# A two-layer graph-attention kernel: reordered rounding, feed-forward and vector work in four of its sixteen attention steps

**Trace summary.** How to read it: one execution, slowest core, us unless ns; L and a number is a source line. 1 busy time by engine, 2 the same in 40 slices (tenths; PEclk the granted TensorE clock), 3 DMA queues, 4 the chain that set the end, 5 groups by cost and what they waited for, 6 DMA issues and landing times.

```text
span 274.4 us, 6095 instructions; the slowest of 8 cores (272.6 to 274.4 us)
## 1 busy us (share of the span) xinstructions
PE 259.0 (94%) x2080; PEld 227.8 (83%) x2080; DVE 180.9 (66%) x608; ACT 158.6 (58%) x480; POOL 151.6 (55%) x182
## 2 busy tenths in 40 slices
PE   2999899999999999999999899999999999999990
PEld 2888677899788799888899788788999988899980
DVE  2548867999988957737596581679565654426664
ACT  3448877998798677484855875598200267530000
POOL 1005745687858685588789877639931346003331
PEclk9999999999999999999999999999999999999997
DMA  6999472003402420600013102314122012000011
GB/s 171 272 173 277 73 184 110 2 4 117 145 15 103 130 45 29 194 12 1 2 42 105 31 1 88 92 51 127 49 57 60 0 57 61 0 0 2 30 45 41
DMA packets 17102, 20.58 MB, mean 75 GB/s; under 512 B 3376, under 2 KB 16304, under 8 KB 17072
## 3 DMA queue, kind: packets, MB, share of 16 engines
q1 hardware_dynamic: 17072, 20.20, 27.1%
HBM read 17.05 MB, written 3.15 MB: 74 GB/s over the span
## 4 chain that ended last, share of the span: by engine, by line
PE 76%; DMA 9%; DVE 7%; ACT 3%; issue 2%; SPq 1%; POOL 0%; POOLq 0%; DVEq 0%
PE bank L631 18%; PE bank L611 18%; PE bank L481 12%; PE bank L577 9%; DMA stage<-in_L_gnn_Wo_dram 6%; PE bank L478 6%; PE bank L547 5%; DMA stage<-in_L_gnn_Wk_dram 3%; PE bank L561 3%; PE bank L523 2%; ACT probs L727 2%; DVE w_slot L867 1%; PE bank L567 1%; DVE row_abs L931 1%; PE bank L534 1%
## 5 line engine op out<-in xcount | busy, mean ns | idle before, releaser
L727 ACT ACTIVATE probs<-scores,neg_max 128x128 f32<-128x128 f32 x160 | 62.1, 393 | 12.1 <-DVE neg_max L922 10.5
L611 PE MATMUL bank<-xT,w_slot 128*128 128x512 f32 x216 | 51.0, 392 | 1.1 <-DVE xT L970 1.1
L1154 POOL TENSOR_TENSOR probs<-probs,weight 128x512 f32<-128x512 f32 x40 | 40.6, 1041 | 16.6 <-DVE weight L943 14.7
L611 PEld LDWEIGHTS bank<-xT,w_slot 128*128 128x128 f32 x216 | 40.1, 188 | 9.7 <-issue 1.7
L922 DVE CUSTOM_DVE_ANT_0 scores<-bank,adj 128x128 f32<-128x128 f32 x160 | 35.0, 285 | 0.5 <-PE bank L523 0.3
L727 ACT ACTIVATION_READ_ACCUMULATOR probs<-scores,neg_max 128x1 f32 x160 | 30.6, 191 | 0.0
L739 ACT ACTIVATE pT<-bank 128x512 f32<-128x512 f32 x40 | 21.0, 589 | 11.0 <-PE bank L547 11.0
L481 PE MATMUL bank<-xT,w_slot 128*128 128x512 f32 x108 | 27.0, 397 | 0.0
L980 DVE TENSOR_TENSOR gT<-bank,gT 128x512 fp32r<-128x512 f32 x24 | 16.2, 689 | 16.1 <-ACT gT L778 15.9
L1200 POOL TENSOR_TENSOR z_scalars<-z_scalars,minus_half 128x1 f32<-128x1 f32 x8 | 6.4, 798 | 33.5 <-DVE z_scalars L995 33.5
L481 PEld LDWEIGHTS bank<-xT,w_slot 128*128 128x128 f32 x108 | 19.7, 188 | 4.0
(11 more groups left out here) (128 smaller groups left out, 516.0 us busy)
## 6 DMA issues: line engine op xcount, KB each, us to landing
stage<-in_L_gnn_w_dram SPq DMA_DIRECT2D x8, 576.0 KB, 5.7
x_nat<-in_x_dram SPq DMA_DIRECT2D x2, 768.0 KB, 17.3
x<-x_nat SPq DMA_DIRECT2D x8, 192.0 KB, 4.0
v<-x SPq DMA_DIRECT2D x8, 192.0 KB, 3.6
out_dram<-xb SPq DMA_DIRECT2D x7, 192.0 KB, 1.9
probs<-in_x_turned_dram SPq DMA_DIRECT2D x3, 256.0 KB, 5.2
pT<-in_x_turned_dram SPq DMA_DIRECT2D x1, 768.0 KB, 14.7
stage<-in_L_gnn_Wk_dram SPq DMA_DIRECT2D x3, 192.0 KB, 5.5
```

Of the source, the lines that this page charges most:

```text
L611: mm = pe.matmul(f_banks[F_AT[k]], w[:, a, c, (m % PIECE) * P:(m % PIECE + 1) * P], xT[:, b, c, :], start=i == 0, stop=i == len(todo) - 1)
L727: op = act.activation(probs[:, n % 2, h, :], scores[:, h, :], ACT.Exp, scale=-1.0, bias=neg_max[:, n % 2, h:h + 1], accum_out=row_sum[:, n ...
L1154: pool.tensor_tensor(probs[:, n % 2, hs, :], probs[:, n % 2, hs, :], weight[:, n % 2, hs].unsqueeze(2).to_broadcast([P, HB, P]), ALU.mult) ...
```

**Timings so far.**

| | before |
|---|---|
| time, median of 3 runs (lowest to highest) | 276.54 us (276.15 to 277.25) |
| the profiled execution's own time | 276.32 us |
| its span, slowest core (all cores) | 274.4 us (272.6 to 274.4) |
| PE matmuls busy | 259.0 us, 94% |
| PE weight loads busy | 227.8 us, 83% |
| DVE busy | 180.9 us, 66% |
| ACT busy | 158.6 us, 58% |
| POOL busy | 151.6 us, 55% |
| granted TensorE clock, mean of the core | 0.994 |
| chain that ended last, share of PE | 76% |

**Computes.**

```python
def L0(x, bias, Wq, Wk, Wv, bv, Wo, bo):             # 12 heads of 32
    q, k, v = heads(x @ Wq.T), heads(x @ Wk.T), heads(x @ Wv.T + bv)
    a = q @ k.T * 384 ** -0.5 + bias
    a = nan_to_num(softmax(where(all(a == 0, axis=-1), -inf, a)))
    return (a @ v) @ Wo.T + bo

def L1(x, bias, ...):                                # 8 heads of 48
    s = (x @ wq + bq) @ (x @ wk + bk).T * 48 ** -0.5 + bias
    x = rmsnorm(x + (softmax(s) @ (x @ wv + bv)) @ wo + bo, alpha1, gamma1)
    return rmsnorm(x + silu(x @ w1 + b1) @ w2 + b2, alpha2, gamma2)

x = layernorm(x + L0(x, adj, ...))                   # x: (64, 128, 384) f32
x = layernorm(x + L1(x, adj, ...))
```

**Modification.** Three orders are changed. In step 13 `high_h` stands on ACT ahead of the first exponentials of step 14 (it stood behind them), and `low_h` on DVE stands ahead of the residual of step 12 (it stood behind it). In step 14 PE does `first(0, 1)` ahead of the output product of step 13. At the end of the steps that are followed by `EARLY` work (n = 4 and n = 8) DVE does `low_o(n)` ahead of `weigh(n + 1)`, the reciprocals. The number of instructions is unchanged.

```diff
--- before.py
+++ after.py
@@ -72,8 +72,7 @@
 EMPTIED_BEFORE = {use: LATER[i - JB] if i >= JB else ("K", 0, i) for i, use in enumerate(LATER)}
 
 TURN_STEP = G * (PHASES - 1) + 1
-HELD_EARLY = {TURN_STEP + 2: [3]}
-HELD_BEFORE = {TURN_STEP + 1: [1]}
+HELD_EARLY = {TURN_STEP + 1: [1], TURN_STEP + 2: [3]}
 HELD_AFTER = {TURN_STEP: [0], TURN_STEP + 1: [2], TURN_STEP + 2: [4]}
 HELD = 5
 
@@ -658,8 +657,6 @@
                     output(n - 1)
                 for use in BEFORE[n]:
                     project(*use)
-                for m in HELD_BEFORE.get(n, []):
-                    first(0, m)
                 turn_probs(n)
                 for use in AFTER[n]:
                     project(*use)
@@ -811,6 +808,9 @@
                     act.wait_ge(bias_scaled, 1)
                 for use in EARLY[n]:
                     high(*use)
+                if n == TURN_STEP:
+                    for c in range(DC):
+                        high_h(0, c)
                 exps(EXPS_FIRST[n])
                 for use in MIDDLE[n]:
                     high(*use)
@@ -818,11 +818,6 @@
                     hold(m)
                 for use in BEFORE[n]:
                     high(*use)
-                for m in HELD_BEFORE.get(n, []):
-                    hold(m)
-                if n == TURN_STEP:
-                    for c in range(DC):
-                        high_h(0, c)
                 for q in range(of(n).nb):
                     copy_pT(n, q)
                 if scores_next(n) and n > N - G:
@@ -1044,6 +1039,9 @@
                     add_adjacency(n + 1)
                 if n == 0:
                     low_w("O0")
+                if n == TURN_STEP:
+                    for c in range(DC):
+                        low_h(0, c)
                 if n > 0:
                     residual(n - 1)
                 if n > 0:
@@ -1052,9 +1050,6 @@
                     evacuate(*use)
                 for name in SPLIT_AT.get(n - 1, []):
                     low_w(name)
-                if n == TURN_STEP:
-                    for c in range(DC):
-                        low_h(0, c)
                 for use in BEFORE[n]:
                     evacuate(*use)
                 ahead = more and EARLY[n + 1]
@@ -1063,6 +1058,8 @@
                         evacuate(*use)
                 if more and n + 1 < N:
                     largest(n + 1)
+                if ahead:
+                    low_o(n)
                 if more and not scores_next(n):
                     weigh(n + 1)
                 if not ahead:
@@ -1070,7 +1067,8 @@
                         evacuate(*use)
                 if scores_next(n):
                     weigh(n + 1)
-                low_o(n)
+                if not ahead:
+                    low_o(n)
 
 
             low_w("w13")
```

**Effect.** The kernel now needs 0.66% less time.

| | before | after |
|---|---|---|
| time, median of 11 runs each (lowest to highest) | 277.08 us (276.15 to 279.04) | 274.97 us (274.21 to 276.80) |
| ratio, 95% interval | | 0.9934 (0.9914 to 0.9953) |
| profiled execution: time, span of the slowest core | 276.32 us, 274.4 us | 274.40 us, 272.5 us |
| spans of all cores | 272.6 to 274.4 us | 270.9 to 272.5 us |

The account below looks back on a forecast made before the run. The prediction took TensorE to set the end, so its idle time counts. Gains of 1.07 (step 13), 0.28 (step 14) and 0.25 us (step 4) sum to 1.6 us, giving 275.0 us, range 274.3 to 276.3 us.

Parts of the forecast that it names:

- TensorE sets the end, so only its idle time counts: From the late attention steps onward the chain of waits runs almost wholly over TensorE's products; only its idle time matters.
- Step 13 gives the whole 1.07 us wait: Step 13: the three `low_h` chunks start about 2.1 us earlier, so `first(0, 0)` no longer waits; 1.07 us go.
- ScalarE loses little by rounding the turned rows first: Step 13: ACT loses little with `high_h` first, since it idled before its exponentials; no size given.
- Step 14 gives the 0.28 us wait for the low half of the attention result: Step 14: a 2.2 us product put ahead of the output product covers its wait for the low half; 0.28 us go.
- The low half ahead of the reciprocals at the end of step 4 gives some 0.25 of the output product's 0.43 us wait: End of step 4: without reciprocals between reduction and low half, some 0.25 of 0.43 us TensorE idle time goes.
- The same move in step 8 gives nothing: Step 8: the low half came right behind ACT's high half and the output product had no wait; nothing won.
- GpSimd's scaling of step 14's probabilities keeps some 1.8 us of room ahead of their turn: Step 14: turn about 1.4 us forward, scaling 0.8 us back; of 4 us room some 1.8 us is left.
- The way to the other side that was named: GpSimd slips further; turns of steps 14 and 15 wait about 1.5 us each, 278.0 us; slower by over 0.5%: 0.05.
- the sum of 1.6 us: Whole kernel: gains of steps 13, 14 and 4, 1.07 + 0.28 + 0.25 us, with nothing behind to take them back.

**Why the prediction was right, and where its sum was short.**

The main cause of the measured 1.83 us (0.66%; 277.08 us before, 274.97 us after, ratio 0.9934) is that TensorE no longer waits for the low half of the turned rows in step 13: 1.32 us less between the first turn of step 13 and the first feed-forward product (5.04 us before, 3.72 after). With step 13's order alone changed that stretch is 3.72 us and the ratio 0.9949; with it put back and all else kept, 5.04 us and 0.996.

- *TensorE sets the end, so only its idle time counts.* Held. The stretches behind the changed steps have the same median length before and after (20.11 us from the turn of step 15 to the feed-forward block's second products, 76.00 us from there to the last matmul), so what was won in steps 5, 13 and 14 reached the end whole: from the turn of step 4 to the end of the span the median core took 208.5 us before and 206.6 us after.
- *Step 13 gives the whole 1.07 us wait.* The mechanism was right and the term too small: 1.32 us. The wait in the profile is counted from the modelled end of the matmuls ahead. In the kernel after, the product starts 0.25 us before that end, so closing the gap wins 1.07 + 0.25. With VectorE's order alone changed the wait was 0.19 us and the stretch 0.44 us over its least, the same 0.25 us once more. The Trainium skill's page "Perfetto Trace Analysis", section "Per-instruction lifecycle: what the profiler-reported window actually captures", says that the reported window of a matmul runs from its prefetch to an estimated end, with writes that are pipelined. The trace agrees, with rows of successive matmuls that overlap by 0.25 us where nothing is waited for.
- *ScalarE loses little by rounding the turned rows first.* Held: its copies of step 13's turned probabilities start 4.06 us behind the first turn, where they had started 4.14 us behind it. Its move is needed for the whole gain, though: VectorE's move alone shortened the stretch by 0.88 us, ScalarE's move alone by nothing, and both together by 1.32 us.
- *Step 14 gives the 0.28 us wait for the low half of the attention result.* Held, with 0.32 us: the product put ahead starts 0.06 us before the modelled end of the scores (156.12 against 155.57 + 0.61), where the output product had started 0.28 us behind. It doesn't depend on step 13: with that put back, it is 5.80 us from step 13's product of probabilities and values to the turn of step 14, as against 5.79 us with the whole change and 6.11 us before.
- *The low half ahead of the reciprocals at the end of step 4 gives some 0.25 of the output product's 0.43 us wait.* Too small again: 0.32 to 0.33 us, and of a larger gap, since from start to start 0.66 us were lost there before and 0.33 us still are. The forecast let the low half of the attention result start at the reported end of the reduction, 71.79. But VectorE's next instruction started at 71.71 in the kernel before, 1.66 us behind the start of a reduction whose row is 1.74 us long, and in the kernel after the low half took just that place, 1.66 us behind. It starts 0.34 us earlier, and TensorE with it. The same section of the Trainium skill's page "Perfetto Trace Analysis" says that on VectorE the next instruction may begin its prefetch before the write of the last one is acknowledged, which is where the window ends. The trace agrees, with a start 0.08 us before the end of the row ahead.
- *The same move in step 8 gives nothing.* Held: from the keys' products in step 5 to the first turn of step 13 it is 75.39 us before and after.
- *GpSimd's scaling of step 14's probabilities keeps some 1.8 us of room ahead of their turn.* The number held: in the kernel after the scaling ends at 158.10 and the turn starts at 159.88, so 1.78 us. But that is partly luck, as two misses cancelled. Counted from the first turn of step 13, the turn moved 1.64 us forward (forecast 1.4) and the scaling only 0.56 us back (forecast 0.8), because VectorE began the low half 0.2 us sooner than forecast and the residual of step 12 came 0.58 us later, not 0.8. The way to the other side that was named, turns that wait for GpSimd, didn't come about, but it came close one step later: the scaling of step 15 ends at 167.52 and its turn starts at 167.72. In the kernel before there were 2.25 us (166.70 + 2.04 against 170.99). The residual of step 13, with which GpSimd's work for that scaling begins, now stands behind one more product of TensorE: it starts 7.64 us ahead of that turn (160.08 and 167.72), where it was 9.67 us (161.32 and 170.99). The product moved ahead in step 14 is what takes this room: with step 13's order put back and the rest of the change kept it is 0.16 to 0.21 us on the eight cores, and with step 13's order alone changed 2.19 to 2.24 us. These are the rows, core 0, first of the kernel before and then of the kernel after:

```profile
166.70 2.04 POOL L1154 TENSOR_TENSOR probs<-probs,weight 128x512 f32<-128x512 f32 x2
...
170.99 1.03 PE L547 MATMUL bank<-ident,probs 128*128 128x128 f32 x8
```

```profile
165.48 2.04 POOL L1152 TENSOR_TENSOR probs<-probs,weight 128x512 f32<-128x512 f32 x2
...
167.72 1.04 PE L546 MATMUL bank<-ident,probs 128*128 128x128 f32 x8
```

So the sum of 1.6 us should have been 1.9. The three stretches measured 1.32 + 0.32 + 0.32 = 1.96 us, with 0.05 us lost in the two between and behind them. The forecast of 275.0 us lies next to the measured 274.97 partly by chance: it was reckoned from a median of three runs, 276.54 us, and eight more runs moved that of the kernel before to 277.08.

**What to carry to other kernels.**

Where one engine sets the end, list its few waits and move the work they wait for into idle time of the engine that does it; then find the next wait that this engine or its neighbour would set, as here ScalarE's order became worth 0.44 us only behind VectorE's. Count a gap on TensorE from start to start of its matmuls, as the idle time that a row names falls short by the overlap that unbroken matmuls have. The same count shows what is left: behind the turn of rows in step 5 some 0.33 us, as the low half of the attention result still stands behind VectorE's 1.74 us reduction; putting it ahead of that reduction was not tried. And watch what moves back: the room of GpSimd's scaling in step 15 shrank from 2.25 to 0.20 us, so a further gain on TensorE there is likely to run into it, which was not tried either.

**What the runs showed of the hardware.**

Between step 5 and the turn of step 15, the eight cores and six kernels agree to some hundredths of a microsecond in the stretches that their programs share: 75.37 to 75.41 us from step 5 to step 13. (In the stretch from the feed-forward block's second products to the last matmul single cores took up to 76.58 us where the others took 76.00.) Nearly all spread of a span comes from the start: from the turn of step 4 to the end seven cores of the kernel after took 206.5 to 206.6 us and one took 207.1 us, but a core reaches the turn of step 4 at 64.1 us at the earliest and 66.5 us at the latest. The wait for the first weights was 4.8 us on core 0 of the kernel before and 6.2 us on core 0 of the one with VectorE's order of step 13 alone changed. The waits of core 0 of that last one, in the same view as above:

```profile
PE bank L508 <- DVE w_slot L1021: 6.2, 1, 6.2
PE bank L577 <- DVE oT L948: 0.7, 2, 0.4
PE bank L611 <- DVE xT L970: 0.2, 1, 0.2
```

Why the loads at the start differ from core to core was not tried.
